# Reordering the cross attention inside an interleaved decoder pass, and weighing values for two units at a time

## What was changed

In step 0 of a pass the first block's cross scores move behind the second block's cross values and the transposes of the normed rows; VectorE's order in that step changes with it. In step 2 the transposed queries and keys of the next pair stand ahead of the first block's cross weighing. The values are weighed in even steps alone, for two units each time; `probs_T` grows from two to four buffers for that, and `mixed` moves into the `shared` tile, to columns that staged weights had used before.

```diff
--- before.py
+++ after.py
@@ -88,6 +88,9 @@
         feat = shared[:, 0:4 * GT].rearrange("p (k c t) -> p k c t", k=2, c=DC)
         values = shared[:, 4 * GT:4 * GT + G * 2 * VW].rearrange("p (g s n) -> p g s n", g=G, s=2)
 
+        mixed_at = 4 * GT + G * 2 * VW
+        mixed = shared[:, mixed_at:mixed_at + G * 2 * D].rearrange("p (j s n) -> p j s n", j=G, s=2)
+
         bqkv = sb("bqkv", [P, 3 * D])
         bo = sb("bo", [P, D])
         bxv = sb("bxv", [P, 2, VW])
@@ -122,7 +125,7 @@
         v_aug = sb("v_aug", [P, G, H, 2 * HD])
         nmax = sb("nmax", [P, 8, HU])
         probs_a = sb("probs_a", [P, 4, HU, T])
-        probs_T = sb("probs_T", [P, 2, HU, T])
+        probs_T = sb("probs_T", [P, UNITS, HU, T])
         outT = sb("outT", [P, 2, UNITS, T])
         rec = sb("rec", [P, 2, H])
         heads = sb("heads", [P, 2, D])
@@ -142,7 +145,6 @@
         xrec = sb("xrec", [P, 2, 2])
         xprobs = sb("xprobs", [P, 2, 2, T])
         xprobs_T = sb("xprobs_T", [P, 2, 2, T])
-        mixed = sb("mixed", [P, 2, 2, D])
         mixedT = sb("mixedT", [P, 2, 2, 2 * DC, T], F32R)
         diff = sb("diff", [P, 2, D])
         base = sb("base", [P, 2, D])
@@ -637,19 +639,21 @@
                     last = pe.transpose(bank[2][:, h * T:(h + 1) * T], probs_a[:, t, h], ident[:])
                 last.then_inc(probsT_done, 1)
 
-            def weigh_values(g, j, t):
-                if not exists(g):
-                    return
-                n = G * g + j
-                if t == 0:
+            def weigh_values(g, j, half):
+                if not exists(g):
+                    return
+                n = G * g + j
+                if half == 0:
                     need(pe, v_ready, n + 1)
 
                     need(pe, pre1_ready, n - 1)
-                need(pe, (probsT_even, probsT_odd)[t % 2], UNITS // 2 * n + t // 2 + 1)
-                last = None
-                for h in range(HU):
-                    last = pe.matmul(bank[3 + j][2 * HD * h:2 * HD * (h + 1), t * T:(t + 1) * T], v_aug[:, j, HU * t + h, :],
-                                     probs_T[:, t % 2, h], start=True, stop=True)
+                need(pe, probsT_even, UNITS // 2 * n + half + 1)
+                need(pe, probsT_odd, UNITS // 2 * n + half + 1)
+                last = None
+                for t in (2 * half, 2 * half + 1):
+                    for h in range(HU):
+                        last = pe.matmul(bank[3 + j][2 * HD * h:2 * HD * (h + 1), t * T:(t + 1) * T], v_aug[:, j, HU * t + h, :],
+                                         probs_T[:, t, h], start=True, stop=True)
                 last.then_inc(av_done, 1)
 
             def transpose_out(g, j):
@@ -863,12 +867,14 @@
                 for s in range(G * UNITS):
                     transpose_probs(*unit(i, s))
                     scores(*unit(i, s + 2))
-                    weigh_values(*unit(i, s - 1))
+                    if s % 2 == 0:
+                        g, j, t = unit(i, s - 1)
+                        weigh_values(g, j, t // 2)
                     if s == 0:
-                        cross_scores(i - 2, 0)
                         cross_values(i - 2, 1, 0)
                         for j in range(G):
                             transpose_xn(i - 3, j)
+                        cross_scores(i - 2, 0)
                     if s == 1:
                         transpose_out(i - 1, 1)
                         cross_scores(i - 2, 1)
@@ -878,8 +884,8 @@
                     if s == 2:
                         transpose_cross(i - 2, 0)
                         transpose_heads(i - 1, 1)
+                        transpose_qk(i + 1, 0)
                         cross_weigh(i - 2, 0)
-                        transpose_qk(i + 1, 0)
                     if s == 3:
                         project_out(i - 1, 1)
                         transpose_cross(i - 2, 1)
@@ -934,9 +940,9 @@
                 if not exists(g):
                     return
                 u = UNITS * (G * g + j) + t
-                need(act, av_done, u - 1)
+                need(act, av_done, 2 * (G * g + j) + t // 2 - 1)
                 need(act, probsT_done, u + 1)
-                act.activation(probs_T[:, 1].rearrange("p h t -> p (h t)"), bank[2][:], ACT.Copy).then_inc(probsT_odd, 1)
+                act.activation(probs_T[:, t].rearrange("p h t -> p (h t)"), bank[2][:], ACT.Copy).then_inc(probsT_odd, 1)
 
             def qkT_out(g, j):
                 if not exists(g):
@@ -952,7 +958,7 @@
                     return
                 n = G * g + j
                 need(act, out_done, n - 1)
-                need(act, av_done, UNITS * (n + 1))
+                need(act, av_done, 2 * (n + 1))
                 act.activation(outT[:, j].rearrange("p u t -> p (u t)"), bank[3 + j][:], ACT.Copy).then_inc(outT_ready, 1)
 
             def heads_out(g, j):
@@ -1138,7 +1144,7 @@
                 if not exists(g):
                     return
                 n = G * g + j
-                need(dve, av_done, UNITS * (n - 1))
+                need(dve, av_done, 2 * (n - 1))
                 need(dve, v_done, n + 1)
                 dve.tensor_tensor(v_aug[:, j, :, 0:HD], bank[5][:, 0:D].rearrange("p (h k) -> p h k", h=H),
                                   bqkv[:, 2 * D:3 * D].rearrange("p (h k) -> p h k", h=H), ALU.add).then_inc(v_ready, 1)
@@ -1163,9 +1169,9 @@
                 if not exists(g):
                     return
                 u = UNITS * (G * g + j) + t
-                need(dve, av_done, u - 1)
+                need(dve, av_done, 2 * (G * g + j) + t // 2 - 1)
                 need(dve, probsT_done, u + 1)
-                dve.tensor_copy(probs_T[:, 0].rearrange("p h t -> p (h t)"), bank[2][:]).then_inc(probsT_even, 1)
+                dve.tensor_copy(probs_T[:, t].rearrange("p h t -> p (h t)"), bank[2][:]).then_inc(probsT_even, 1)
 
             def normalise_heads(g, j):
 
@@ -1354,9 +1360,9 @@
                         probs_out(*unit(i, s))
                     maxima(*unit(i, s + 2))
                     if s == 0:
+                        values_out(i - 2, 1, 0)
+                        norm1_stats(i - 1, 0)
                         cross_maxima(i - 2, 0)
-                        norm1_stats(i - 1, 0)
-                        values_out(i - 2, 1, 0)
                     if s == 1:
                         normalise_heads(i - 1, 1)
                         cross_maxima(i - 2, 1)
```

## The program it belongs to

```python
x = _layernorm(x + _L0_attn_ref(x, ...))            # causal, 16 heads of 16, rotary q and k
x = _layernorm(x + _L0_xattn_ref(x, ctx_1024, ...)) # cross attention both ways, gated
x = _layernorm(x + _L0_ffn_ref(x, ...))             # 16 experts, 512 tokens each

# in _L0_attn_ref, for each head
scores = jnp.einsum('bhtd,bhsd->bhts', q, k)
probs = jax.nn.softmax((scores + mask) / jnp.sqrt(jnp.float32(dh)), axis=-1)
out = jnp.einsum('bhts,bhsd->bhtd', probs, v)

# in _L0_xattn_ref
scores = jnp.einsum('bqh,bkh->bqk', Q_char, K_sub) * scale
char2sub = jnp.einsum('bqk,bkh->bqh', jax.nn.softmax(scores, axis=-1), V_sub)
scores2 = jnp.einsum('bqh,bkh->bqk', Q_sub, K_char) * scale
sub2char = jnp.einsum('bqk,bkh->bqh', jax.nn.softmax(scores2, axis=-1), V_char)
gate = jax.nn.sigmoid(jnp.einsum('blh,oh->blo', concatenate([char2sub, sub2char]), Wg) + bg)
return gate * char2sub + (1 - gate) * sub2char
```

## Where the time went without the edit

| | |
|---|---|
| median of 3 runs | 1895.81 us (1894.02 to 1898.46) |
| the profiled execution's own time | 1899.69 us |
| its span | 1897.8 us |
| TensorE matmuls busy (PE) | 1572.4 us, 83% |
| VectorE busy (DVE) | 1459.4 us, 77% |
| ScalarE busy (ACT) | 950.4 us, 50% |
| GpSimd busy (POOL) | 1065.6 us, 56% |

### Its profile

One profiled execution on the slowest core, in us unless ns is written; L12 is line 12 of the kernel. 1 busy time (PEld: TensorE's weight loads), 2 busy tenths in 40 slices (PEclk: granted clock), 3 DMA queues, 4 the chain that ended last, 5 costly groups with the idle time before them and its releaser, 6 DMA issues. The chain is left out here.

```text
span 1897.8 us, 41605 instructions
## 1 busy us (share of the span) xinstructions
PE 1572.4 (83%) x12341; PEld 1375.2 (72%) x12466; DVE 1459.4 (77%) x3491; ACT 950.4 (50%) x2607; POOL 1065.6 (56%) x1467
## 2 busy tenths in 40 slices
PE   5899999999999999999999999711349999999950
PEld 4788888888888888888888888610238887888850
DVE  4588888888888888888888878668938787777735
ACT  2556656665665665666566566300224444333416
POOL 4555555655555565565555563300047888888733
PEclk8899999999999999999999999955669999999985
DMA  5433333343333333243333332010034554445428
GB/s 178 119 86 118 110 108 103 112 112 91 119 107 108 103 112 117 89 126 107 98 115 111 108 98 80 30 36 0 1 98 133 138 123 126 131 112 137 106 36 341
DMA packets 152993, 203.22 MB, mean 107 GB/s; under 512 B 27936, under 2 KB 130208, under 8 KB 147184
## 3 DMA queue, kind: packets, MB, share of 16 engines
q1 hardware_dynamic: 136880, 176.88, 29.6%
q0 software_dynamic: 14336, 17.35, 5.3%
q10 hardware_dynamic: 1728, 8.39, 1.1%
HBM read 134.28 MB, written 68.26 MB: 107 GB/s over the span
## 5 line engine op out<-in xcount | busy, mean ns | idle before, releaser
L929 ACT ACTIVATE probs_a<-bank,nmax 128x128 f32<-128x128 f32 x1024 | 297.1, 400 | 11.8 <-DVE nmax L1159 10.8
L1910 PE MATMUL cbank<-xeT,w 128*128 128x512 f32 x768 | 197.4, 416 | 31.1 <-ACT h_full L1964 25.8
L1964 ACT ACTIVATE h_full<-cbank,b 128x512 f32<-128x512 f32 x128 | 88.1, 688 | 237.4 <-PE cbank L1910 181.0
L1910 PEld LDWEIGHTS cbank<-xeT,w 128*128 128x128 f32 x768 | 151.4, 200 | 72.3 <-ACT h_full L1964 31.4
L1159 DVE TENSOR_REDUCE nmax<-bank 128x4 f32<-128x512 f32 x256 | 174.3, 681 | 13.3 <-PE bank L622 12.9
L1927 PE MATMUL cbank<-w,h 128*128 128x256 f32 x1536 | 183.8, 280 | 0.6 <-DVE h L2008 0.6
L1927 PEld LDWEIGHTS cbank<-w,h 128*128 128x128 f32 x1536 | 180.7, 188 | 1.8 <-DVE h L2008 1.0
L637 PE MATMUL bank<-ident,probs_a 128*128 128x128 f32 x1024 | 154.7, 274 | 0.3 <-DVE probs_T L1168 0.2
L622 PE MATMUL bank<-kstack,qstack 128*128 128x256 f32 x512 | 150.9, 376 | 1.4 <-ACT probs_a L929 1.4
L637 PEld LDWEIGHTS bank<-ident,probs_a 128*128 128x128 f32 x1024 | 122.3, 142 | 10.1 <-issue 0.6
L1862 POOL DMA_INDIRECT x_rows<-y,scatter_rows x64 | 107.6, 1681 | 18.0 <-issue 18.0
(11 more groups left out here) (267 smaller groups left out, 4484.4 us busy)
## 6 DMA issues: line engine op xcount, KB each, us to landing
qk_halves<-qkT SPq DMA_DIRECT2D x64, 512.0 KB, 2.7
w_raw<-in_w SPq DMA_DIRECT2D x32, 1024.0 KB, 4.9
qstack<-qk_halves SPq DMA_DIRECT2D x192, 128.0 KB, 2.9
kstack<-qk_halves SPq DMA_DIRECT2D x384, 64.0 KB, 2.8
normed_rows<-row SPq DMA_DIRECT2D x64, 136.0 KB, 1.8
xT_raw<-in_xT SPq DMA_DIRECT2D x64, 128.0 KB, 2.4
xb<-in_x SPq DMA_DIRECT2D x32, 256.0 KB, 2.7
cT_raw<-in_cT SPq DMA_DIRECT2D x32, 256.0 KB, 3.0
```

The lines of the kernel that those rows point to most:

```text
L929: last = act.activation(probs_a[:, t, h], bank[t % 2][:, h * T:(h + 1) * T], ACT.Exp, bias=nmax[:, UNITS * j + t, h:h + 1])
L1910: last = pe.matmul(bank[m % 2][:], w1[:, k, a, c, m * P:(m + 1) * P], xeT[:, b, c, :], start=(s == 0 and c == 0), stop=(s == 2 and c == DC ...
L1964: act.activation(h_full[:, m % 2], bank[m % 2][:], ACT.Gelu, bias=b1[:, k, m:m + 1]).then_inc(gelu_ready, 1)
```

## A guess before measuring

TensorE was taken to bound the attention stage; filling its two waits gives 1.7 us a pass at best, 54 us for 32 passes, with about 1.25 us kept, 40 us, so 1856 us, range 1840 to 1882 us.

## Measured

The kernel now needs 2.9% less time.

| | before | after |
|---|---|---|
| median | 1896.37 us (1894.02 to 1898.46, 4 runs) | 1839.19 us (1836.74 to 1841.6, 4 runs) |
| span of the profiled execution | 1897.8 us | 1839.6 us |
| TensorE matmuls busy | 1572.4 us | 1539.8 us |
| VectorE busy | 1459.4 us | 1443.0 us |
| one pass in the steady part | 36.67 us | 34.82 us |

The ratio is 0.9708 (95% interval 0.9685 to 0.9732): 57 us less. A pass is measured from one start of the transposes of the normed rows to another, many passes on: before from 245.71 to 1052.35 us over 22 passes, after from 196.75 to 1032.31 us over 24. The pass is 1.85 us shorter, and 31 to 32 such passes are the whole gain. The end of the stage says the same: the last of the 32 groups of these transposes starts at 1237.49 us before and at 1176.19 us after, 61.3 us earlier, and from there the profiled execution of after takes 2.9 us longer to its last matmul.

The account below looks back on a forecast made before the run.

Parts of the forecast that it names:

- TensorE bounds the stage, and its idle time is two waits of 1.7 us a pass together: Attention stage, 200 to 1100 us: TensorE busy 857.45 of 900 us; two waits, 42.6 us together, are all its idle time.
- The wait of the cross scores, 1.4 us a pass: TensorE's cross scores (L779) wait for VectorE's biased values, 34.7 us in 25 waits; filled in full or nearly, 1.3 us a pass.
- The short wait ahead of the cross weighing, 0.3 us a pass: TensorE's cross weighing (L798) waits for ScalarE's copy, 7.9 us in 25 waits; filled, but 0 to 0.3 us paid back elsewhere.
- VectorE's router steps: What the transposed queries would now wait for, VectorE being nearly continuous there; no size given.
- the routed rows would wait for VectorE's query sums: After the reordering, the routed rows wait for VectorE's query sums, a way for time to come back; no size given.
- Weighing in pairs would give nearly nothing: Weighing of values on TensorE: pairing by itself gives nearly nothing; eight matmuls cost 0.36 us start to start wherever they stand.
- The ceiling of 54 us: Both TensorE waits filled with nothing paid back: 1.7 us a pass at best, 54 us for 32 passes.
- VectorE's order as the way to a slower kernel (1905 us): VectorE's serial order becomes the bound; TensorE waits over 1.7 us a pass at crossings, 1905 us; chance of slower 0.08.
- ScalarE's mixed values: Ready only about 0.6 us before TensorE takes them, with 0.7 us of TensorE's work ahead gone; time may come back.

## Afterwards

### Why the prediction was right in direction and short in size

The main cause of the measured 57 us (1896.37 to 1839.19 us) is the reordering. It puts other matmuls into the 1.4 us in which TensorE stood idle in every pass, waiting for VectorE's cross values ahead of the first block's cross scores: with the orders alone (one unit still weighed in every step) the kernel took 1855.34 us, 39.7 us less than the 1895.07 us of before on the same chip. The rest comes from weighing the values for two units at a time, which halves the number of times that TensorE goes over to the 128x32 column form and back: with the halves of each pair weighed apart, and all else as after, the kernel took 1854.35 us, 15 us more than after.

| kernel | time, us | one pass, us | TensorE busy in it | idle in it |
|---|---|---|---|---|
| before (medians of three sets of runs) | 1895.07 to 1896.70 | 36.67 | 34.93 | 1.73 |
| pairing alone | 1881.99 | 36.11 | 34.08 | 2.03 |
| orders alone | 1855.34 | 35.26 | 34.97 | 0.29 |
| pairs, halves apart | 1854.35 | 35.31 | 35.06 | 0.25 |
| after, cross scores put back | 1882.08 | 36.09 | 34.22 | 1.87 |
| after, queries put back | 1840.45 | 34.81 | 33.96 | 0.85 |
| after | 1839.19 | 34.82 | 33.92 | 0.90 |
| after, two root operations left out | 1818.92 | 34.23 | 33.79 | 0.44 |

- **TensorE bounds the stage, and its idle time is two waits of 1.7 us a pass together.** Right. The two waits were all of the idle time in 200 to 1100 us (42.6 of 900 us), and filling them left 0.29 us of idle time a pass where the pairing was absent.
- **The wait of the cross scores, 1.4 us a pass, would be filled nearly in full, and about 40 us kept.** Right for the orders: 1.41 us a pass against the forecast 1.25 us, and 39.7 us. That the 40 us came out so closely is in part luck: 32 passes of 1.41 us are 45 us, and the two profiled executions differ by 45.8 us (1899.69 and 1853.94 us), though the medians differ by 39.7 us.
- **The short wait ahead of the cross weighing, 0.3 us a pass, would be filled by the transposes of the next pair's queries and keys, but paid back elsewhere.** Right. With these transposes alone put back behind the weighing the pass took 34.81 us and the kernel 1840.45 us, within the spread of after. One wait was exchanged for another: 10.1 us for the rotated queries against 8.2 us for the cross probabilities, in 900 us. The forecast named VectorE's router steps as what the queries would wait for; it was GpSimd's rotation. That the routed rows would wait for VectorE's query sums came true (12.9 us in the window).
- **Weighing in pairs would give nearly nothing, since eight matmuls cost 0.36 us wherever they stand.** Wrong, and this is the step that failed. 0.36 us was the price of eight matmuls (one unit) *and* of leaving their form. Sixteen in a row take 0.57 us, so the matmuls themselves cost 0.21 us for eight; leaving the form costs some 0.15 us, and entering it 0.09 us. All eight visits of a pass before stood alone, so no row of that trace held a longer run of these matmuls to set against them. It did hold a sign: a weight load that starts 0.11 us ahead of its matmul between groups of one form starts together with it at each change of form. Four visits fewer took 0.85 us a pass off TensorE's busy time without the reordering and 1.05 us with it. Net, the pairing brought 13 us without the reordering and 16 to 17 us with it. The ceiling of 54 us, worked out from idle time alone, was therefore no ceiling.
- **Why the pairing did not bring its full 30 us (four visits of 0.24 us in 32 passes).** 0.3 us a pass of it came back as idle time without the reordering, 0.6 us with it. About half of the 0.6 us is a chain that TensorE now meets early: GpSimd's roots of the second norm, VectorE's normed rows (1.71 us) and query sums. TensorE waited 12.9 us for those sums in the window, against 4.0 us with the orders alone. Leaving out two operations of the roots, 0.57 us, shortened the pass by 0.58 us, to 34.23 us, and removed this wait. So after the change this chain sets the pass together with TensorE. The rest is the wait for GpSimd's rotated queries: 10.1 us, against 0.3 us with the orders alone, and still 10.0 us with the shorter roots. What it would bring to shorten the rotation, no run shows.
- **VectorE's order as the way to a slower kernel (1905 us).** It did not come to that. VectorE's cross maxima stand behind the row statistics now, and TensorE waited for neither, nor for ScalarE's mixed values. With the orders alone 0.29 us of idle time a pass were left; the pairing on top of them raised it to 0.90 us.

The forecast of 1856 us missed by 17 us, which is the pairing's term; the time came out at the low end of the range (1840 us), 0.8 us beyond it.

The Trainium skill, "TensorEngine Tiling (Array Packing)", section Key Properties, says that changing the tiling mode, and not just the tile, drains the TensorE. The traces agree: a visit to the 128x32 form costs 0.24 us beyond its matmuls, the cost follows the number of visits, and at each change of form the first weight load starts with its matmul and not 0.11 us ahead.

### What to carry to other kernels

Where small matmuls in a tiled form stand between full ones, count the visits and not only the matmuls, and put the work of several steps into one visit if the buffers allow it. Read the price of a group from start to start, with what stands before and behind it, and do not take it for a property of the group. When a busy engine is made faster by x, expect less than x: look for the chain that has the least slack beside it, and shorten that one next, even where its engine is busy for less than two thirds of the time, as GpSimd was here (62%).

### What the runs showed of the hardware

- TensorE's change between the 128x128 and the 128x32 form costs about 0.09 us on entering and 0.15 us on leaving at a granted clock of 1.00 (four visits fewer took 0.85 to 1.05 us a pass off its busy time). In TensorE's matmul rows it shows as busy time and not as a wait. The rows of its weight loads show it: 0.11 us of lead ahead of the matmuls within a form, none at a change of form.
- Two operations of GpSimd on 128x2 elements, recorded at 0.19 and 0.22 us each, cost 0.57 us from start to start in a dependent chain, and the kernel 20 us over its passes.
